# Low parts of a head's queries and keys taken from PSUM, and its scale folded into the query weights

### Which function is being tuned?

```python
x = L0_attn_x                                  # (1, 2048, 128)
xn = _layernorm(x, axis=-1)
# _L0_attn_ref(xn, ...): H, HD, D = 16, 64, 128
Q = (x @ Wq.T + bq).reshape(B, N, H, HD)
K = (x @ Wk.T + bk).reshape(B, N, H, HD)
V = (x @ Wv.T + bv).reshape(B, N, H, HD)
scores = jnp.einsum('bnhd,bmhd->bhnm', Q, K)
scores = scores * (SCALE * adaptive_scale)[None, :, None, None] / TEMP     # SCALE = HD ** -0.5
w = jax.nn.softmax(scores, axis=-1)
attn = jnp.einsum('bhnm,bmhd->bnhd', w, V).reshape(B, N, H * HD)
y = x + (attn @ Wo.T + bo)
# then a layernorm; its product with silu of an expert layer's output goes into x, and the second block follows
```

### What was edited?

ScalarE now writes only the high part, for all heads but the first. VectorE makes the low part in one operation from the projection in PSUM, the bias and the high part, in the unit of the projection and no longer two units later. The scale of a head, which was applied to the projection, is multiplied into the query weights when they are split, and the constant 1/8 goes into the exponential. The splitting takes five small VectorE operations instead of four. What waited for the high part to free the bank (the next projection and the maxima) now waits for the low part.

```diff
             def projection(f, n):
                 s = f % 2
                 if n == 0:
-                    pe.wait_ge(head_step, f * HEAD_STEPS + W_SPLIT)
+                    pe.wait_ge(head_step, (f + 1) * HEAD_STEPS)
                 if f == 0:
                     pe.wait_ge(low_ready, n + 1)
                     pe.wait_ge(added, R1_ADDED + n + 1)
                     ge(pe, proj_done, n - 1)
                 if f == 1:
-                    pe.wait_ge(proj_done, f * NB + n)
+                    pe.wait_ge(split, f * NB + n)
                 if f > 1:
 
                     pe.wait_ge(max_taken, taken((f - 1) * NT + 4 * n))
-                    pe.wait_ge(proj_done, f * NB + n)
+                    pe.wait_ge(split, f * NB + n)
                 out = proj_bank(f, n)
                 pe.matmul(out, w_high[s][:, :], blk(xn_high, n), start=True, stop=False)
                 pe.matmul(out, w_high[s][:, :], blk(xn_low, n), start=False, stop=False)
...
                 if nt == 0:
                     pe.wait_ge(k_doubled, (g + 1) * NB * 16)
                 pe.wait_ge(max_taken, taken(g * NT + nt))
-                pe.wait_ge(proj_done, min(H * NB, (g + 1) * NB + nt // 4 + 1))
+                pe.wait_ge(split, min(H * NB, (g + 1) * NB + nt // 4 + 1))
                 q = slice(nt * P, (nt + 1) * P)
                 for mb in range(0, NB, 2):
                     pe.matmul(bank(M_BANK + mb), q_row[s][0:HD, q], blk(k_stack[s], mb)[0:HD, :], start=True, stop=True)
...
                 else:
                     act.activation(ctxT[:, :], job_bank(j), ACT.Identity, bias=K.col(C_BV + i)).then_inc(job_done, 1)
 
-            def whole(f, n):
+            def whole(n):
+                act.wait_ge(proj_ready, n + 1)
+                act.wait_ge(head_step, BIAS_SET)
+                ge(act, split, n - 1)
+                act.activation(kq32(n), proj_bank(0, n), ACT.Identity, bias=kq_bias[0][:, 0:1])
+
+            def high(f, n):
                 act.wait_ge(proj_ready, f * NB + n + 1)
-                act.wait_ge(head_step, f * HEAD_STEPS + COLS_SET)
-                ge(act, split, f * NB + n - (0 if f == 1 else 1))
-                act.activation(kq32(f, n), proj_bank(f, n), ACT.Identity, bias=kq_cols[f % 2][:, 1:2],
-                               scale=kq_cols[f % 2][:, 0:1])
-
-            def high(f, n):
-                act.activation(blk(k_stack[f % SETS], n), proj_bank(f, n), ACT.Identity, bias=kq_cols[f % 2][:, 1:2],
-                               scale=kq_cols[f % 2][:, 0:1]).then_inc(proj_done, 1)
+                act.wait_ge(head_step, f * HEAD_STEPS + BIAS_SET)
+                act.activation(blk(k_stack[f % SETS], n), proj_bank(f, n), ACT.Identity,
+                               bias=kq_bias[f % 2][:, 0:1]).then_inc(proj_done, 1)
 
             def expert_weights(c):
                 act.wait_ge(f0_w_loaded[c % 2], c // 2 * 16 + 16)
...
                     sorted_x(j // 2 + 1)
                 rectified(j)
                 if j in SECOND_HEAD_AT:
-                    whole(1, SECOND_HEAD_AT[j])
                     high(1, SECOND_HEAD_AT[j])
                 if j in V_TILES:
                     units_of_values(V_EARLY + V_TILES.index(j), V_EARLY + V_TILES.index(j) + 1)
...
                     u = h * STEPS + k
                     act.wait_ge(scored, u + 1)
                     ge(act, pv_done, u + 1 - PBUF)
-                    act.activation(blk(prob, u % PBUF), unit_bank(u), ACT.Exp).then_inc(exp_done, 1)
+                    act.activation(blk(prob, u % PBUF), unit_bank(u), ACT.Exp, scale=float(HD) ** -0.5).then_inc(exp_done, 1)
                     if (h, k) == ROOT_AT:
                         norm2.scalar(act)
                     if (h, k) in JOB_AT:
                         job(JOB_AT[h, k])
                     if projection_at(h, k):
-                        whole(*projection_at(h, k))
-                    if k > 0 and projection_at(h, k - 1):
-                        high(*projection_at(h, k - 1))
+                        high(*projection_at(h, k))
             for what in jobs_of(H).values():
                 job(what)
 
...
             def weights(g):
                 s = g % 2
                 dve.wait_ge(w_loaded[s], g // 2 * 32 + 32)
-                dve.tensor_copy(w_high[s][:, :], w_kq[s][:, :]).then_inc(head_step, 1)
-                dve.tensor_scalar(kq_cols[s][:, 0:1], head_cols[s][:, 1:2], float(HD) ** -0.5, None,
-                                  ALU.mult).then_inc(head_step, 1)
-                dve.wait_ge(head_step, g * HEAD_STEPS + W_ROUNDED)
-                dve.tensor_tensor(w_low[s][:, :], w_kq[s][:, :], w_high[s][:, :], ALU.subtract).then_inc(head_step, 1)
-                dve.wait_ge(head_step, g * HEAD_STEPS + COLS_SCALED)
-                dve.tensor_tensor(kq_cols[s][:, 1:2], head_cols[s][:, 0:1], kq_cols[s][:, 0:1],
-                                  ALU.mult).then_inc(head_step, 1)
+                dve.tensor_copy(w_high[s][:, 0:HD], w_kq[s][:, 0:HD]).then_inc(head_step, 1)
+                dve.tensor_scalar(w_high[s][:, HD:P], w_kq[s][:, HD:P], head_cols[s][:, 2:3], None, ALU.mult).then_inc(head_step, 1)
+                dve.tensor_tensor(kq_bias[s][:, 0:1], head_cols[s][:, 0:1], head_cols[s][:, 1:2], ALU.mult).then_inc(head_step, 1)
+                dve.wait_ge(head_step, g * HEAD_STEPS + K_ROUNDED)
+                dve.tensor_tensor(w_low[s][:, 0:HD], w_kq[s][:, 0:HD], w_high[s][:, 0:HD], ALU.subtract).then_inc(head_step, 1)
+                dve.wait_ge(head_step, g * HEAD_STEPS + Q_ROUNDED)
+                dve.scalar_tensor_tensor(out=w_low[s][:, HD:P], in0=w_kq[s][:, HD:P], scalar=head_cols[s][:, 2:3],
+                                         in1=w_high[s][:, HD:P], op0=ALU.mult, op1=ALU.subtract).then_inc(head_step, 1)
 
             def low(f, n):
 
                 s = f % SETS
                 dve.wait_ge(proj_done, f * NB + n + 1)
-                dve.tensor_tensor(blk(q_stack[s], n), kq32(f, n), blk(k_stack[s], n), ALU.subtract).then_inc(split, 1)
+                dve.scalar_tensor_tensor(out=blk(q_stack[s], n), in0=proj_bank(f, n), scalar=kq_bias[f % 2][:, 0:1],
+                                         in1=blk(k_stack[s], n), op0=ALU.add, op1=ALU.subtract).then_inc(split, 1)
 
             def maximum(g, nt):
                 at = (g % 2) * NT + nt
...
             for h in range(H):
                 for k in range(STEPS):
                     u = h * STEPS + k
-                    if k > 1 and projection_at(h, k - 2):
-                        low(*projection_at(h, k - 2))
+                    if projection_at(h, k):
+                        low(*projection_at(h, k))
                     if k > 0 and (h, k - 1) in JOB_AT:
                         job(JOB_AT[h, k - 1])
                     for g, m in maxima_at(h, k):
...
     import numpy as np
     i = {k: np.asarray(v) for k, v in i.items()}
     heads = lambda w: w.reshape(H, HD, D).transpose(0, 2, 1)
-    root = np.full((H, HD), float(HD) ** 0.5, np.float32)
+    one, scale = np.ones((H, HD), np.float32), np.repeat(i["L0_attn_adaptive_scale"][:, None], P, axis=1)
     head_cols = np.stack([np.concatenate([i["L0_attn_bk"].reshape(H, HD), i["L0_attn_bq"].reshape(H, HD)], axis=1),
-                          np.concatenate([root, np.repeat(i["L0_attn_adaptive_scale"][:, None], HD, axis=1)], axis=1)],
-                         axis=2)
+                          np.concatenate([one, scale[:, HD:]], axis=1), scale], axis=2)
     cols = np.stack([i["L0_attn_bo"], i["L0_ffn_in_proj_b"][2 * D:], i["L1_attn_bq"], i["L1_attn_bk"],
                      *i["L0_attn_bv"].reshape(H // 2, P)]).T
     rows = np.concatenate([i[n] for n in ("L0_ffn_ln1_g", "L0_ffn_ln1_b", "L0_ffn_ln2_g", "L0_ffn_ln2_b",
```

More of the change, by code:

```diff
@@ L549, in first_block @@
         w_kq, w_high, w_low = some("w_kq", P), some("w_high", P, F16), some("w_low", P, F16)
-        head_cols, kq_cols = some("head_cols", 2), some("kq_cols", 2)
+        head_cols, kq_bias = some("head_cols", 3), some("kq_bias", 1)
         wo = sb("a0_wo", D)
@@ L558, in first_block @@
         all_ones, minus16 = sb("all_ones", P, F16, 2), sb("minus_ident", P, F16)
-        kq32 = lambda f, n: ctxT[:, :] if f == 1 else blk(kq32_both, n % 2)
+        kq32 = lambda n: blk(kq32_both, n % 2)
         O = ps[:, O_BANK:O_BANK + 2, 0:TPB * OW].rearrange("p b (j w) -> p b j w", w=OW)
@@ L629, in first_block @@
         head_step = sem("head_step")
-        W_ROUNDED, COLS_SCALED, W_SPLIT, COLS_SET, HEAD_STEPS = 1, 2, 3, 4, 4
+        K_ROUNDED, Q_ROUNDED, BIAS_SET, HEAD_STEPS = 1, 2, 3, 5
         q_moved, low_moved, k_doubled, high_moved = (sem(n) for n in ("q_moved", "low_moved", "k_doubled", "high_moved"))
@@ L781, in _ @@
                 if h + 3 < H:
-                    sp.wait_ge(head_step, (h + 1) * HEAD_STEPS + COLS_SET)
+                    sp.wait_ge(head_step, (h + 2) * HEAD_STEPS)
                     load(h + 3)
@@ L1083, in _ @@
                 if j in V_TILES:
```

(6 more changed lines are left out.)

### What does the profiler show before the change?

One profiled execution on the slowest core, in us unless ns is written; L12 is line 12 of the kernel. 1 busy time (PEld: TensorE's weight loads), 2 busy tenths in 40 slices (PEclk: granted clock), 3 DMA queues, 4 the chain that ended last, 5 costly groups with the idle time before them and its releaser, 6 DMA issues. The chain is left out here.

```text
span 1600.7 us, 45895 instructions
## 1 busy us (share of the span) xinstructions
PE 1431.0 (89%) x18465; PEld 858.1 (54%) x18465; DVE 1038.6 (65%) x1286; ACT 915.3 (57%) x1563; POOL 1276.4 (80%) x1262
## 2 busy tenths in 40 slices
PE   5659989899999999999999999999999998198892
PEld 3417855455555555555555555555555555154682
DVE  7786557766766676777666666766666620886454
ACT  5415536566666666665666666666666664266551
POOL 4472459899999998998999999999999998277064
PEclk9659999999999999999999999999999999599996
DMA  5422211101100100110000100110010000232213
GB/s 180 127 77 51 67 59 32 33 19 27 23 19 20 29 20 18 23 26 19 21 20 20 27 21 19 27 22 20 18 24 15 3 2 2 100 97 72 71 44 101
DMA packets 62047, 64.56 MB, mean 40 GB/s; under 512 B 11904, under 2 KB 54344, under 8 KB 61584
## 3 DMA queue, kind: packets, MB, share of 16 engines
q1 hardware_dynamic: 57232, 52.11, 12.6%
q0 software_dynamic: 4608, 9.51, 1.8%
HBM read 22.37 MB, written 15.88 MB: 24 GB/s over the span
## 5 line engine op out<-in xcount | busy, mean ns | idle before, releaser
L1298 POOL TENSOR_TENSOR prob_space<-prob_space 128x512 f16<-128x512 f32 x1024 | 1058.3, 1063 | 72.8 <-ACT prob_space L1218 49.7
L1218 ACT ACTIVATE prob_space<-ps 128x512 f32<-128x512 f32 x1024 | 605.0, 598 | 423.4 <-PE ps L897 418.3
L1341 DVE TENSOR_REDUCE top<-ps 128x1 f16<-128x2048 f32 x242 | 554.5, 2292 | 188.4 <-PE ps L945 188.1
L827 PEld LDWEIGHTS ps<-values,prob_space 128*128 128x128 bf16 x4096 | 385.7, 98 | 215.9 <-issue 70.1
L827 PE MATMUL ps<-values,prob_space 128*128 128x65 f16 x4096 | 488.5, 195 | 2.3 <-POOL prob_space L1298 1.6
L829 PE MATMUL ps<-values,prob_space 128*128 128x64 f16 x4096 | 485.9, 196 | 0.0
L830 PE MATMUL ps<-values,prob_space 128*128 128x65 f16 x4096 | 483.3, 193 | 0.0
L829 PEld LDWEIGHTS ps<-values,prob_space 128*128 128x128 bf16 x4096 | 386.8, 98 | 92.2 <-issue 12.7
L896 PE MATMUL ps<-set 128*128 128x512 f16 x1024 | 390.7, 382 | 4.6 <-DVE yT L1318 3.0
L897 PE MATMUL ps<-set 65*128 65x512 f16 x1024 | 392.6, 383 | 0.0
L830 PEld LDWEIGHTS ps<-values,prob_space 128*128 128x128 f16 x4096 | 386.1, 100 | 0.0
(11 more groups left out here) (395 smaller groups left out, 1938.8 us busy)
## 6 DMA issues: line engine op xcount, KB each, us to landing
set<-set SPq DMA_DIRECT2D x320, 64.0 KB, 1.9
contexts<-in_f_w SPq DMA_DIRECT2D x8, 512.0 KB, 4.0
yT<-in_f_w SPq DMA_DIRECT2D x12, 288.0 KB, 2.8
sorted<-values SPq DMA_DIRECT2D x1, 2600.0 KB, 9.7
sorted<-d_empty SPq DMA_DIRECT2D x1, 2600.0 KB, 7.7
f_rows<-sorted SPq DMA_DIRECT2D x1, 2080.0 KB, 10.7
yT<-chosen SPq DMA_DIRECT2D x8, 256.0 KB, 3.3
prob_space<-sorted SPq DMA_DIRECT2D x1, 1560.0 KB, 9.1
```

The costliest lines, as they stand in the source:

```text
L827: pe.matmul(o, buf(prob_high, j), v[:, 0:OW], start=(mt == 0 and j == 0), stop=False, skip_group_check=True)
L1218: act.activation(blk(prob, u % PBUF), unit_bank(u), ACT.Exp).then_inc(exp_done, 1)
L1298: pool.tensor_tensor(blk(prob_low, u % PBUF), blk(prob, u % PBUF), blk(prob_high, u % PBUF), ALU.subtract).then_inc(low_done, 1)
L1341: dve.reduce_max(top[:, at:at + 1], ps[:, M_BANK:M_BANK + NB, :].rearrange("p b w -> p (b w)"), AX_X).then_inc(max_taken, 1)
```

### How fast was the old version?

| what | before |
|---|---|
| median of 3 runs | 1600.39 us (1599.85 to 1600.55) |
| profiled execution, its own time and span | 1602.5 us, 1600.7 us |
| TensorE busy | 1431.0 us (89%) |
| VectorE busy | 1038.6 us (65%) |
| ScalarE busy | 915.3 us (57%) |
| GpSimd busy | 1276.4 us (80%) |
| ScalarE, fp32 copy of a projection (L1126) | x60, 46.7 us, mean 778 ns |
| ScalarE, high part of a projection (L1130) | x64, 49.5 us, mean 773 ns |
| VectorE, an operation of 128x512 with one operand in PSUM and one in SBUF (L1416, in the expert stage) | x40, mean 692 ns |

### What happened to the run time?

Faster: a run takes 0.56% less time than it did.

| what | before | after |
|---|---|---|
| median of 5 runs each | 1599.85 us (1596.34 to 1600.55) | 1591.26 us (1588.41 to 1592.05) |
| ratio to before | | 0.9944 (95% interval 0.9931 to 0.9956) |
| profiled execution, its own time and span | 1602.5 us, 1600.7 us | 1588.41 us, 1586.6 us |

The kernel became 8.6 us faster. The two profiled executions lie 14 us apart, more than the medians, so the traces are read for where time went and the medians for how much.

What follows compares the result with a forecast made beforehand. The prediction took GpSimd to bound the attention loop, with TensorE close behind. From 1600.4 us it took 5.5 for the stall and 3 for other low parts, added 1 for the weights: 1593 us, between 1582 and 1600.

Steps and rivals of the forecast that it cites:

- GpSimd bounds the loop: Attention loop: GpSimd holds it, 1024 subtractions of about 1.06 us, 1058.3 us busy, 72.8 us idle; TensorE close behind.
- ScalarE's copies are worth little by themselves: ScalarE is not the limit, so dropping its 60 fp32 copies (46.7 us) was claimed to win little alone.
- The 6.53 us low part makes a 6.18 us stall, and it goes: Low part at 227.90 us: waits for GpSimd, which then idles 6.18 us; with a PSUM operand about 5.5 us go.
- The other low parts are worth a tenth of their excess, 3 us: VectorE's remaining 55 low parts: 29 us of excess over 692 ns, mostly hidden by buffers; a tenth counted, 3 us.
- A fifth operation in the weights costs 1 us: Weights of a head, five operations instead of four: in 13 heads at most 9 us of VectorE, 1 us counted.
- The count of operations that must wait: Weights of a head: three operations instead of two read two SBUF operands; one more wait of 668 ns in 13 heads.
- Half of the heads were to hide the wait: Weights' added operation: half of the heads hide its wait behind GpSimd, so 1 us of at most 9 counts.
- The sum: Whole kernel: 1600.4 - 5.5 - 3 + 1 = 1593 us.
- The rival that made the weights the danger: Longer weights and the low part ahead of the contexts delay every head's maxima: about 1607 us; slower was given 0.11.

### Why was the prediction right in its total and wrong in its terms?

The kernel went from 1599.85 to 1591.26 us, a ratio of 0.9944 (0.9931 to 0.9956); 1593 us had been predicted. The main cause is that VectorE's low part, 56 times in the attention loop, no longer takes both its operands from SBUF. As long as it did, it and GpSimd's subtractions held each other up: six low parts took 3.24 to 6.53 us, and the maxima and TensorE came late behind them. With one operand in PSUM, every low part takes 750 to 753 ns. When the loop is cut at every 16th of GpSimd's 1024 subtractions, the stretches at these six became 15.8 us shorter; another 12.4 us were won in small pieces elsewhere, whose cause is not told apart. Set against this is the new splitting of the weights, five small operations instead of four, which alone made the kernel before 22.1 us slower (17.3 us lost behind it between the kernels before and after); the 8.6 us are what was left. That the place of the operands decides is shown by an added operation: one more VectorE operation per projection, read by nothing, put the kernel after at 1619.17 us with both operands in SBUF and at 1588.05 us with one in PSUM. In the traces of these two the loop differs by 27.4 us, and 25.8 of them lie in the stretches at the five places where the added operation took over 6 us.

- **GpSimd bounds the loop, and ScalarE's copies are worth little by themselves.** The first held only in part. TensorE was busier than GpSimd in the loop (307.3 against 292.6 of 320 us in its middle, before), and where GpSimd had idle time its length did not count: with the added operation from SBUF, 24 stretches had GpSimd's subtractions together 0.44 to 0.48 us longer and took the same time within 0.03 us. The second was not isolated. With the copies, the later high part and the later low part put back, and the low part still from PSUM, the kernel took 1608.76 us, but there TensorE waited 20.1 us for the low part, which reads the bank that the maxima write. The prediction has no term for that wait; at the early place of the kernel after, the trace shows none.
- **The 6.53 us low part makes a 6.18 us stall, and it goes.** Held: the stall is 1.60 us after. The estimate was 5.5 us; 4.6 went.
- **The other low parts are worth a tenth of their excess, 3 us, because buffers hide the long ones.** This is the step that failed first. Five more low parts took 3.24 us, and the stretches of 16 units around them became 1.76 to 2.78 us shorter, 10.8 us together: the buffers did not hide them. With the new splitting in place, taking the low part from PSUM at its early place, without the copies, was worth 29.5 us (1620.72 to 1591.26), where 8.5 had been summed; 12.0 of them came with the operand from PSUM alone. The prediction also took a subtraction as fixed at about 1.06 us. It was not: beside a low part from SBUF it took 1.33 us instead of 1.04, 17.0 us over 55 of them and the whole fall of GpSimd's busy time from 1058.3 to 1041.5 us. But in 11 stretches GpSimd's subtractions together became 0.29 to 0.44 us shorter and the time stayed the same within 0.03 us, so only a part of the 17.0 us was won.
- **A fifth operation in the weights costs 1 us.** The second failed step, and the larger. The fold of the scale into the weights alone, with copies and low parts as before, took 1620.72 us, 22.1 us more than the kernel before it. In the traces six stretches, each behind one of the 13 splittings, hold 22.1 us. The count of operations that must wait was wrong: not only those with two operands in SBUF wait for GpSimd, but the conversion and the scaled conversion of 64 columns too, each for about one subtraction (0.77 and 1.08 us in one head). In that head three of four operations waited before and all five with the fold, two more and not one. Half of the heads were to hide the wait: in five of the 13 splittings the five operations did take only 0.9 us together, but over the loop GpSimd's idle time rose by 17.8 us. In two heads of the kernel after a conversion took 6.72 us and left GpSimd idle for 6.24. Without the splitting in the loop, with the later heads on the weights of two earlier ones, the kernel took 1562.85 us: 28.4 us hang on it.
- **The sum.** Gain 29.5 instead of 8.5, cost 22.1 instead of 1: the two errors nearly cancel, and that the total came out within 2 us was luck. The rival that made the weights the danger, 1607 us, named the right place at about half of its price. An estimate, if the terms simply add: had the low part been worth no more than was summed, the kernel would have been slower by some 14 us (22.1 - 8.5).

The Trainium skill, "SBUF — State Buffer", section "Who interferes with whom", says that a VectorE instruction with two SBUF inputs contends with a GpSimd instruction that reads SBUF, and one with at most one SBUF input outside the two-port modes does not; the traces agree, with 958 ns as the median of the added operation with two operands in SBUF and waits up to 6.67 us, against 741 to 743 ns for all 56 with one in PSUM. The same section of the Trainium skill says that casts and tensor_scalar can enter two-port modes and then contend, when their operands meet the conditions for it; the conversion's 6.72 us agrees.

Left open: what ScalarE's copies cost alone. In the loop before, TensorE's transposes of the maxima waited 27 times for an exponential of ScalarE, 6.3 us in all, and in the kernel after not once (the weight loads ahead of them waited 20.9 us before and 12.8 after), so the copies may have had a part, but no run has them alone. Open is also why the fold alone shows 3.5 us more of GpSimd's busy time than the kernel before (1061.8 against 1058.3): the trace has it in the same 55 subtractions beside a low part, which were longer by 21.2 us there instead of 17.0, but not the reason.

### What carries over to other kernels?

Beside a stream of GpSimd subtractions, a VectorE operation is priced by where its operands lie: 56 of 128x512 with one operand in PSUM cost nothing here, and with both in SBUF 31.1 us, nearly all of it where five of them took over 6 us. So look at the longest durations of an operation and at what stands behind them, and not only at its mean. A longer instruction also shows as busy time of its engine, but it costs time only where that engine has no idle time: compare stretch by stretch before calling busy time a gain. Count every small SBUF operation that meets the stream as up to one subtraction of GpSimd's time, whatever its size (0.77 to 1.14 us for five of them in one head). Taking an operand from PSUM makes the bank wait for the reader (20.1 us of TensorE's time when the reader came late), so the reader has to move forward as well.

### What was not expected of the hardware?

- A waiting VectorE operation is passed by several GpSimd subtractions in a row, not by one: 6.72 us for a conversion of 64 columns whose median over all heads is 0.34 us, until GpSimd's row of 15 ended.
- GpSimd's subtraction gets longer too, 1.33 us instead of 1.04, where VectorE's operation came first.
- A multiplication of a single column with both operands in SBUF took 1.04 us beside GpSimd and 0.15 us when GpSimd was idle.
